# Five reorderings in one graph kernel: attention ends, feed-forward halves, neighbour sums by tile, wide gate products, a buffer of its own for the fourth norm's rows

**Profile.** The page is one execution under the profiler, slowest core; times in us unless marked ns, Lnnn a source line. Parts: engine busy times, 40 slices in busy tenths (PEclk is TensorE's granted clock), DMA queues, the critical chain, the costliest instruction groups (busy, mean ns, idle before and its releaser), DMA issues.

```text
span 491.9 us, 5957 instructions
## 1 busy us (share of the span) xinstructions
PE 454.6 (92%) x2107; PEld 333.7 (68%) x2107; DVE 309.4 (63%) x580; ACT 192.4 (39%) x265; POOL 164.3 (33%) x107
## 2 busy tenths in 40 slices
PE   3999997688869899889899999999999999999996
PEld 2456543334446778768678888888888888888865
DVE  5999845999975995877696223813361336142865
ACT  5878716546120531152351235222522342236240
POOL 3000141112242984539150433434342444145200
PEclk9999999999979999989998999999999999999999
DMA  8760000000030125202220023202321222220002
GB/s 267 205 225 1 1 1 23 0 1 0 1 107 0 52 94 198 85 1 107 88 83 4 0 98 139 95 12 87 120 88 71 87 107 85 87 85 1 0 1 85
DMA packets 22474, 34.34 MB, mean 70 GB/s; under 512 B 5680, under 2 KB 5936, under 8 KB 22448
## 3 DMA queue, kind: packets, MB, share of 16 engines
q1 hardware_dynamic: 22160, 33.85, 20.2%
q10 hardware_dynamic: 288, 0.13, 0.1%
HBM read 32.93 MB, written 1.05 MB: 69 GB/s over the span
## 4 chain that ended last, share of the span: by engine, by line
PE 70%; DVE 17%; POOL 5%; issue 3%; ACT 3%; DMA 1%; SPq 0%; POOLq 0%; DVEq 0%
PE ps L1177 15%; PE ps L1179 15%; PE ps L1178 15%; PE ps L1246 6%; PE ps L1239 4%; PE ps L1206 3%; PE ps L1205 3%; DVE rsum L894 3%; PE ps L1232 3%; DVE e_sb L375 2%; DVE stats L721 2%; POOL x_sb L479 1%; POOL w_lo L455 1%; DMA x_sb<-in_x 1%; DVE half_sum L891 1%
## 5 line engine op out<-in xcount | busy, mean ns | idle before, releaser
L454 POOL TENSOR_TENSOR w_lo<-w_stage,w_hi 128x1024 fp32r<-128x1024 f32 x22 | 52.7, 2394 | 137.7 <-ACT w_hi L530 137.7
L530 ACT ACTIVATE w_hi<-w_stage 128x2048 fp32r<-128x2048 f32 x23 | 44.0, 1911 | 73.0 <-PE ps L1179 73.0
L455 POOL TENSOR_TENSOR w_lo<-w_stage,w_hi 128x1024 fp32r<-128x1024 f32 x22 | 57.3, 2606 | 0.0
L1177 PE MATMUL ps<-w_hi,hid_hi 128*128 128x512 f32 x128 | 49.8, 389 | 0.0
L1178 PE MATMUL ps<-w_lo,hid_hi 128*128 128x512 f32 x128 | 49.8, 389 | 0.0
L1179 PE MATMUL ps<-w_hi,hid_lo 128*128 128x512 f32 x128 | 49.8, 389 | 0.0
L1086 DVE TENSOR_SCALAR tmp<-ps,bl 128x512 f32<-128x512 f32 x16 | 12.0, 751 | 52.1 <-ACT hid_hi L672 52.1
L1177 PE MATMUL ps<-T_hi,w_hi 128*128 128x512 f32 (+1 forms) x112 | 41.7, 372 | 1.8 <-DVE T_lo L751 1.4
L1178 PE MATMUL ps<-T_lo,w_hi 128*128 128x512 f32 (+1 forms) x112 | 40.7, 364 | 0.0
L1179 PE MATMUL ps<-T_hi,w_lo 128*128 128x512 f32 (+1 forms) x112 | 40.7, 363 | 0.0
L792 DVE TENSOR_SCALAR one_src<-iota_n,edge_m,edge_w 128x256 f16 x128 | 35.1, 399 | 0.0
(11 more groups left out here) (211 smaller groups left out, 1052.0 us busy)
## 6 DMA issues: line engine op xcount, KB each, us to landing
w_stage<-in_L_gnn_Wr SPq DMA_DIRECT2D x8, 1024.0 KB, 5.3
w_stage<-in_L_gnn_Wl SPq DMA_DIRECT2D x8, 1024.0 KB, 5.3
w_stage<-in_L_gnn_W SPq DMA_DIRECT2D x5, 1024.0 KB, 6.3
x_sb<-in_x SPq DMA_DIRECT2D x4, 256.0 KB, 3.7
w_q<-in_L_gnn_Wq SPq DMA_DIRECT2D x1, 1024.0 KB, 7.5
w_k<-in_L_gnn_Wk SPq DMA_DIRECT2D x1, 1024.0 KB, 10.0
w_v<-in_L_gnn_Wv SPq DMA_DIRECT2D x1, 1024.0 KB, 5.5
w_o<-in_L_gnn_Wo SPq DMA_DIRECT2D x1, 1024.0 KB, 8.9
```

Of the source, the lines that this page charges most:

```text
L454: gp.tensor_tensor(w_lo[s][:, 0:2], stage[s][:, 0:2], f32(w_hi[s][:, 0:2]), ALU.subtract)
L455: gp.tensor_tensor(w_lo[s][:, 2:4], stage[s][:, 2:4], f32(w_hi[s][:, 2:4]), ALU.subtract)\
L530: nc.scalar.activation(w_hi[u % 2][:], stage[u % 2][:], ACT.Copy).then_inc(hi_made, 1)
L1177: nc.tensor.matmul(goal, a_hi, b_hi, start=start, stop=False, **kw)
```

**Timings so far.**

| | before |
|---|---|
| median of 3 executions | 494.54 us (494.07 to 494.81) |
| the profiled execution, its own time | 493.78 us |
| its span in the trace | 491.9 us |
| granted TensorE clock, mean | 0.985 of full speed |
| busy: TensorE / VectorE / ScalarE / GpSimd | 92% / 63% / 39% / 33% |
| chain of waits that ended last: TensorE / VectorE / GpSimd | 70% / 17% / 5% |
| step of a run of 128x512 split products, start to start | 0.23 us |

**Computes.**

```python
# layer 0: masked attention over the edges (8 heads of 64, softmax over axis 1), then a feed-forward part
q, k, v = h @ Wq + bq, h @ Wk + bk, h @ Wv + bv
scores = where(adj == 0, -1e9, q @ k / sqrt(64)); attn = softmax(scores, axis=1)
h1 = layer_norm(h + (attn @ v) @ Wo + bo, g1, be1)
y = layer_norm(h1 + relu(h1 @ W1 + b1) @ W2 + b2, g2, be2)
# layer 1: mean of the neighbours
y = h @ wc + segment_sum((h @ wn)[dst], src) / counts + bias
# layer 2: mixture of 4 experts, the 2 with the largest gates are taken
gates = softmax(h @ gate_W + gate_b)
aggr = segment_sum(h[src], dst) / deg          # the same for all experts in their first step
e_out = relu(sage(relu(sage(h, Wl[e,0], bl[e,0], Wr[e,0])), Wl[e,1], bl[e,1], Wr[e,1]))
# layer 3: normalised graph convolution with self loops
y = relu(segment_sum((h @ W + b)[src] * coef, dst))
```

**Modification.**

- Attention start: the values product of 16 matmuls is cut into parts that are issued at other places, the scores of step 1 are issued behind the centring of step 0, the wait on `ct_ready` goes, and in steps 0 and 1 (DIRECT = 2) the maximum reads the second group of scores directly from PSUM and VectorE makes the whole sum over heads, with GpSimd's half of it dropped in step 1. Two of the four additions of the values' bias move behind later work.
- Attention end: output projection tile 2 is issued ahead of the transpositions of tiles 0 and 1, and the norm's powers on GpSimd ahead of the power for the degrees; VectorE works on norm tile 2 between tiles 1 and 3.
- Feed-forward: the transpositions of tiles 2 and 3 are issued inside the first half; GpSimd splits W1B and W2A between row additions.
- Neighbour sums (layer 1) are issued tile by tile, with all four count tiles of one output tile in a row.
- Layer 2: the high and low rows of the fourth norm have their own buffer (`R4_hi`, `R4_lo`), and ScalarE's wait for all four neighbour sums goes; GpSimd's later expert splits wait for the last transposed low part. The gate logits are computed transposed, by 8 products with 512 moving columns into `gate_rows`, and turned back and summed by 4 small products with `fold`.

```diff
+    R4_hi = place("R4_hi", [P, NT, D], F32R, rVZ + 2 * MAT)
+    R4_lo = place("R4_lo", [P, NT, D], F32R, rVZ + 3 * MAT)
     tmp = place("tmp", [P, NT, D], F32, rEP)
     z_hi = place("z_hi", [P, NT, D], F32R, rEP + MAT)
...
     bl0 = little("bl0", [P, EXPERTS, DT])
     gate_b = little("gate_b", [P, EXPERTS])
     gate_w = little("gate_w", [P, DT, EXPERTS])
-    gw_hi = little("gw_hi", [P, DT, EXPERTS], F32R)
-    gw_lo = little("gw_lo", [P, DT, EXPERTS], F32R)
+    gw = little("gw", [P, DT, 2 * EXPERTS], F32R)
+    gw_hi, gw_lo = gw[:, :, 0:EXPERTS], gw[:, :, EXPERTS:2 * EXPERTS]
     scalars = little("scalars", [P, 2])
...
         def v_bank(t):
-            return (1, 2, 3, 0)[t]
+            return (2, 3, 1, 0)[t]
...
             gp.wait_ge(ct_ready, 1)
-            for k in range(DT):
+            for k in range(DT - 1):
                 split_lo_tile(W1A, k)
-            for i in range(1, STEPS):
+            gp.wait_ge(sums_made, 1)
+            split_lo_tile(W1A, DT - 1)
+            for i in range(DIRECT, STEPS):
...
             gp.wait_ge(prob_done, 2 * STEPS)
             add_row(BO, 2, h_sb, bo_added)
             add_row(BO, 3, h_sb, bo_added)
+            rstd_of(LN1)
+            gp.wait_ge(h_ready, NT)
+            split_lo(W1B)
+            gp.memset(ones[:], 1.0).then_inc(ones_made, 1)
             gp.wait_ge(pow_ask, 1)
             gp.tensor_tensor(isd[:], deg_1[:], half_neg.to_broadcast([P, NT]), ALU.pow).then_inc(pow_made, 1)
-            rstd_of(LN1)
-            for t in range(NT):
-                gp.wait_ge(tr_done, tr_no(T1, t))
+            gp.wait_ge(tr_done, tr_no(T1, NT - 1))
+            add_row(B2, 0, h_sb, b2_added)
+            split_lo(W2A)
+            for t in range(1, NT):
                 add_row(B2, t, h_sb, b2_added)
-            gp.memset(ones[:], 1.0).then_inc(ones_made, 1)
-            split_lo(W1B)
+            split_lo(W2B)
             for t in range(NT):
                 add_row(BETA2, t, x_sb, be2_added)
-            split_lo(W2A)
-            split_lo(W2B)
             split_lo(WN)
             for k, t in ln_order[2 * NT:4 * NT]:
                 power(ln_no(k, t))
...
+            gp.wait_ge(tr_lo, split_no(T4, NT - 1))
             for u in range(FIRST_EXPERT + 1, W_LAST + 1):
                 split_lo(u)
...
             coarse_scores(0, 0)
-            coarse_scores(0, 1)
-            coarse_scores(1, 0)
             for i in range(STEPS):
                 exponentials(i)
-                if i + 1 < STEPS:
+                if i == 0:
+                    coarse_scores(1, 0)
+                if DIRECT <= i + 1 < STEPS:
                     coarse_scores(i + 1, 1)
                 if i == NT + 1:
                     attended_out(0)
...
             split_hi(FIRST_EXPERT)
             split_hi(FIRST_EXPERT + 1)
-            act.wait_ge(gamma_done, NT)
             for t in range(NT):
                 normalise(LN4, t, h_sb, x_sb, ACT.Relu)
                 act.wait_ge(ln_out, ln_out_no(LN4, t))
-                nc.scalar.activation(R_hi[:, t, :], h_sb[:, t, :], ACT.Copy).then_inc(hr_hi_made, 1)
+                nc.scalar.activation(R4_hi[:, t, :], h_sb[:, t, :], ACT.Copy).then_inc(hr_hi_made, 1)
                 if t >= 1:
                     transposed_hi(T4, 0, t - 1)
             transposed_hi(T4, 0, NT - 1)
             for j in range(DT):
                 act.wait_ge(agg_sum, j + 1)
                 nc.scalar.activation(agg_hi[:, j, :], tmp[:, j, :], ACT.Copy).then_inc(agg_hi_made, 1)
+                if j == 0:
+                    act.wait_ge(gate_rows_done, 1)
+                    nc.scalar.activation(gate_rows[0:2 * EXPERTS, :], ps[0:2 * EXPERTS, 3, :], ACT.Copy)\
+                      .then_inc(gate_rows_out, 1)
             act.wait_ge(gexp_ask, 1)
             nc.scalar.activation(gate[:], logit[:], ACT.Exp).then_inc(gexp_done, 1)
...
                 if i >= 1:
                     v.wait_ge(max_done, i)
-                nc.vector.tensor_tensor(s_max[:], s_bf[:, 0:4], s_bf[:, 4:8], ALU.max).then_inc(max_read, 1)
+                if i < DIRECT:
+                    v.wait_ge(coarse_made, i + 1)
+                    v.wait_ge(score_done, 2 * (i + 1))
+                    nc.vector.tensor_tensor(s_max[:].rearrange("p (w b) n -> p w b n", w=2),
+                                            s_bf[:, 0:4].rearrange("p (w b) n -> p w b n", w=2), group_scores(i, 1),
+                                            ALU.max).then_inc(max_read, 1)
+                else:
+                    v.wait_ge(coarse_made, 2 * i)
+                    nc.vector.tensor_tensor(s_max[:], s_bf[:, 0:4], s_bf[:, 4:8], ALU.max).then_inc(max_read, 1)
                 v.wait_ge(max_read, i + 1)
                 link(nc.vector.tensor_tensor(s_max[:, 0:2], s_max[:, 0:2], s_max[:, 2:4], ALU.max))
                 if i >= 1:
                 nc.vector.tensor_tensor(m_bf[:], s_max[:, 0], s_max[:, 1], ALU.max).then_inc(max_done, 1)
             maxima(0)
-            values_in(NT - 1)
             for i in range(STEPS):
                 e = e_bufs[i % E_BUFS]
-                if i + 1 < STEPS:
+                if 1 <= i < STEPS - 1:
                     maxima(i + 1)
+                if i == 1:
+                    values_in(3)
                 v.wait_ge(exp_done, 2 * (i + 1))
...
                 else:
                     link(nc.vector.tensor_tensor(half_sum[:, 0:2], e[:, 4:6], e[:, 6:8], ALU.add))
-                    v.wait_ge(pool_half, i)
+                    v.wait_ge(pool_half, i - DIRECT + 1)
                     link(nc.vector.tensor_tensor(half_sum[:, 0:2], half_sum[:, 0:2], pool_sum[:], ALU.add))
                 nc.vector.tensor_tensor(r, half_sum[:, 0], half_sum[:, 1], ALU.add).then_inc(sums_made, 1)
+                if i == 0:
+                    maxima(1)
+                    values_in(2)
                 v.wait_ge(sums_made, i + 1)
...
             h1_finish(0)
             h1_finish(1)
+            h1_start(2)
             transposed_lo(T1, None, 0)
             transposed_lo(T1, None, 1)
-            h1_start(2)
+            h1_finish(2)
             h1_start(3)
-            h1_finish(2)
             h1_finish(3)
...
             v.wait_ge(cols_in, 16 * (5 + EXPERTS))
-            link(nc.vector.tensor_copy(gw_hi[:], gate_w[:]))
-            nc.vector.tensor_tensor(gw_lo[:], gate_w[:], f32(gw_hi[:]), ALU.subtract).then_inc(gate_split, 1)
+            link(nc.vector.tensor_copy(gw_hi, gate_w[:]))
+            nc.vector.tensor_tensor(gw_lo, gate_w[:], f32(gw_hi), ALU.subtract).then_inc(gate_split, 1)
+            nc.vector.tensor_tensor(fold[:], ident[:, 0:EXPERTS], ident[:, EXPERTS:2 * EXPERTS], ALU.add)              .then_inc(gate_split, 1)
...
                 v.wait_ge(hr_hi_made, t + 1)
-                nc.vector.tensor_tensor(R_lo[:, t, :], h_sb[:, t, :], f32(R_hi[:, t, :]), ALU.subtract)\
+                nc.vector.tensor_tensor(R4_lo[:, t, :], h_sb[:, t, :], f32(R4_hi[:, t, :]), ALU.subtract)\
                   .then_inc(hr_lo_made, 1)
...
-
-                for k in range(DT):
+            def plain_rows_tile(bank, t, src, w, done, steps=(0, 1, 2, 3)):
+
+                for k in steps:
                     last = nc.tensor.matmul(ps[:, bank, :], src[:, k, col(t)], w[:, k, :], start=k == 0,
                                             stop=k == DT - 1)
-                last.then_inc(done, 1)
...
+
+            def values_part(t, *steps):
+                plain_rows_tile(v_bank(t), t, T_sb, w_v, v_done, steps)
             def plain_columns_tile(bank, j, w, done):
                 groups += ready
             pe.wait_ge(q_made, PAIRS)
             pe.wait_ge(raw_in["v"], 16)
-            plain_rows_tile(v_bank(0), 0, T_sb, w_v, v_done)
-            plain_rows_tile(v_bank(1), 1, T_sb, w_v, v_done)
+            values_part(0, 0, 1, 2, 3)
+            values_part(1, 0, 1)
             pe.wait_ge(total_ask, 1)
             nc.tensor.matmul(ps[0:1, 7, 0:1], checked[:, 0:1], one_col, start=True, stop=True).then_inc(total_done, 1)
-            plain_rows_tile(v_bank(2), 2, T_sb, w_v, v_done)
+            values_part(1, 2, 3)
+            values_part(2, 0)
             pe.wait_ge(flag_made, 1)
...
                     pe.wait_ge(neg_made, 1)
-                    pe.wait_ge(ct_ready, 1)
                 elif n == 2:
-                    pe.wait_ge(v_made, NT - 1)
+                    pe.wait_ge(v_made, 2)
                 elif n > 2:
                     pe.wait_ge(exp_done, n - 2)
                 q = slice(half * HN, (half + 1) * HN)
...
             scores(0, 1)
-            plain_rows_tile(v_bank(3), 3, T_sb, w_v, v_done)
-            scores(1, 0)
+            values_part(2, 1, 2)
...
                     plain_rows_tile(wo_bank(0), 0, att_sb, w_o, wo_done)
                 centre(i, 0)
                 centre(i, 1)
+                if i == 0:
+                    scores(1, 0)
+                if i == 1:
+                    values_part(3, 0)
                 if i >= 2:
```

(105 more changed lines are left out.)

**Predicted.** With TensorE busy 92% of the span, gains could come only from its gaps, dropped products and the VectorE-paced attention. 3.5 + 6.8 + 3.5 + 3.1 = 16.9 us, less a little for new waits, gave 478.0 us, range 474.0 to 484.0.

**After the run.** The edit saved 3.2% of the run time.

The kernel after takes 479.43 us (median of 4 executions, 478.85 to 480.14) against 494.46 us of the kernel before beside it (494.07 to 494.81). The ratio is 0.9684, with a 95% interval of 0.965 to 0.9717: 15.0 us less. The profiled execution has a span of 478.1 us and a mean granted clock of 0.988. The two profiled executions differ by 13.8 us and not by 15.0, since the one before (493.78 us) was faster than its median and the one after (479.94 us) slower.

What follows compares the result with a forecast made beforehand.

Steps and rivals of the forecast that it cites:

- the second stage: Attention end into feed-forward: projection tile 2 in TensorE's norm gap, transpositions inside the first half, earlier weight splits; 6.8 us.
- Attention start: Scores to first centring: without the 3.70 us values tile between them, probabilities of step 1 end 3.5 us earlier.
- The first half of the step: Attention start: with the values tile gone from ahead of the first centring, first exponentials start about 4 us earlier.
- The term for what VectorE gives back: Attention start: VectorE loses some by reading f32 scores from PSUM and making the whole head sum in step 1.
- the assumption that the later steps keep their pace of 7.35 us: Attention after step 1: the VectorE-bound steps keep their pace, so the 3.5 us stay.
- Attention end and feed-forward part: From the 3.92 us norm gap on: first half 4.3 us earlier, waits 1.5 us, weight splits 1 us; 6.8 us.
- Fourth norm: First transposition to gate products, 12 us for 9 us of work: earlier first sums and no shared buffer save 3.5 us.
- Gates: Gate logits: 48 products take 5.3 us, 8 wide and 4 small ones 2.2 us; 3.1 us less.
- The strongest way to the other side: Gate chain stalls hidden tiles; late feed-forward split weights each hold TensorE 8 us or more; 496 us, slower 0.03.

**Why the prediction was right, and which of its terms were off.**

The prediction was 478.0 us for a kernel that took 479.43 us, as a sum of four stages worth 3.5, 6.8, 3.5 and 3.1 us, 16.9 us together, of which 15.0 us came. That the total came so close is in part luck: the second stage brought more than its term, and two losses that the sum did not have took the surplus back.

The main cause of the measured gain is at the attention's end. There TensorE had idled 3.92 us for a norm; the change puts one output projection tile, some 3.4 us of work, into that gap. With this tile alone put back behind the gap the kernel took 485.41 us, 6.0 us more than 479.43 us, and 5.3 us of that stand in this place of the traces, the largest single share of the 15.0 us. With the restored gap filled by products of the same size that nothing uses, the kernel took 482.64 us. So the gain of that one move is two things: in the traces 3.3 us of work moved into idle time, and about 2 us that the gap cost by itself. The rest of the 2.8 us between the two runs lies at a later place, where the one execution was at half clock for longer than the other. With the gap empty the granted clock was 0.50 (1.2 instead of 2.4 GHz) for 5.6 us behind it, and with the gap filled it stayed at 1.00. The Trainium skill, TensorE: Matmul & The Clock Gate, section "What's actually happening", says that the throttled clock is the default and that activity releases it; the traces agree, with 0.50 behind the empty gap and 1.00 behind the filled one.

Point by point:

- Attention start. Predicted were 3.5 us, by taking a 3.70 us product for the attention's values away from ahead of the first centring of the scores. The last attended values end 2.2 us earlier in the traces, and with the old start put back the kernel took 481.83 us, 2.4 us more. The first half of the step held: the first exponentials start 4.95 us earlier. The term for what VectorE gives back was too small: it waited 1.76 us for the last part of that values product, which now lies inside step 1, spent 0.69 us on its bias there, and its whole sum over the heads took some 0.5 us more, so that the probabilities of step 1 started 2.75 us earlier and not 3.5. Then the assumption that the later steps keep their pace of 7.35 us failed in one of them, which took 7.95 us, since its scores ran at half clock behind a gap of 2.58 us.
- Attention end and feed-forward part. Predicted were 6.8 us: 4.3 us by filling the gap, 1.5 us by moving transpositions into the first half of the feed-forward product, 1 us by earlier weight splits. Up to the first feed-forward product 5.9 us were gained, more than 4.3, because the sum had no term for the half clock that left with the gap. Of the 5.9 us, 0.6 us stayed when the tile alone was put back; they belong to other moves of this stage. Up to the first product with the second weights 3.1 us followed, against 2.5; no run put these two moves back, so they rest on the traces alone. Then 2.0 us were given back in a step that the prediction did not see: VectorE made the degree diagonals so late that TensorE waited 1.97 us. The change had moved four row additions on GpSimd from ahead of a weight split to behind it. The split already lay beside VectorE's short instructions before the change (2.29 and 2.31 us for two that take 0.17 us alone) and had cost TensorE nothing; with the additions beside the rest of them, all ten took 10.2 instead of 6.2 us. With split and additions held back until the diagonals were made, the two took 0.17 us each, the wait was gone, and the kernel took 476.29 us; 2.0 of these 3.1 us stand at that place in the traces. The Trainium skill, SBUF — State Buffer, section "Who interferes with whom", says that VectorE in a mode that uses both of its port pairs, which a tensor_scalar can enter, excludes GpSimd from the pair that they share, and that whichever issues first holds it for the whole instruction while the other fully blocks. The trace agrees, since the two stalled instructions, both tensor_scalar, end at 176.21 and 178.57 us and the splits beside them at 176.19 and 178.55 us; that they ran in such a mode no run here shows.
- Fourth norm. Predicted were 3.5 us from the order of the neighbour sums, a buffer of its own for the norm's rows and later splits of the experts' weights: 3.0 us in the traces, and 2.7 us when all three were put back together (482.13 us). Which of the three carries it stays open.
- Gates. Predicted were 3.1 us by counting products, 48 narrow ones at 0.11 us against 8 wide ones at 0.23 us and 4 small ones. The traces give 3.5 us up to the first expert product, and 0.5 us more in the expert's first half: the kernel before lost 1.5 us there at half clock behind the narrow products, and the 4 small products, for which the sum had 0.4 us, take 1.0 us. With the narrow products put back into the new kernel it took 485.04 us, 5.6 us more, since there the clock fell in the midst of them. The sum had the number of products right and no term for the clock.
- Further, 1.1 us of lead were lost around the third norm, where the clock was at half for about twice as long as before, from 200.5 to 207.3 us. The new order of the instructions need not bring that: in the run with the filled gap the same instructions, with the same waits of 1.06 and 1.78 us, met the shorter stretch and took 28.2 us from the norm's first transposition to the first neighbour sum, as in the kernel before, and not 29.1 us. What decides between the two stays open.

The four single returns add to 6.0 + 5.6 + 2.7 + 2.4 = 16.7 us, more than 15.0 us: the narrow products cost 5.6 us in the new kernel, where the clock falls earlier among them, against some 4 us in the traces of before and after. The strongest way to the other side that the prediction named was two stalls of 8 us or more, and 496 us; two of 8 us on top of 478.0 us would be 494 us. Both were real but small: behind the gate chain, which VectorE now finishes late, TensorE idled once for 0.51 us and lost 0.8 us of lead, and late split weights held it once, for 0.41 us, where before the change they did twice, for 0.35 and 0.73 us.

**What to carry to other kernels.**

A gap of a few microseconds on TensorE should be costed twice: the idle time itself, and the half-speed stretch behind it, read from the granted clock of that stretch; here the second was more than half of the first (about 2 and 3.3 us). Two single traces can differ by 1 us or more only because one met a half-speed stretch and the other did not, so a difference should be located before it is put down to an edit. When work on GpSimd is moved, look at which VectorE instructions will then run beside it, and how much time they have to spare: short instructions that had been slow without harm became late when more of GpSimd's work came beside them. Count small matmuls with few moving columns as more than their own time, and check the clock behind them.

**What the runs showed of the hardware that was not expected.**

- TensorE's clock fell to half while it was busy without a break, in a run of products with 4 moving columns: at 247.4 us, 2.6 us after the first of them, their step went from 0.11 to 0.21 us, and it was back at full speed only at about 257.7 us, 5.2 us into products of 512 columns. In the kernel before, with the same 48 products, it fell 5.2 us after the first.
- The same program does not always meet the low clock. The kernel after and the five kernels whose program is the same up to the attention's step 3 all had the gap of 2.57 or 2.58 us ahead of that step. In five of these six profiled executions the clock fell to 0.50 for some 3 us there; in the sixth, the kernel whose weight split waits for the degree diagonals, it stayed at 1.00. Of the four executions of the kernel after, two had a mean granted clock of 0.993 and took 478.9 us, and two had 0.988 and 0.989 and took 479.9 and 480.1 us.
- A wait of 1.97 us ahead of the degree products was followed by a granted clock of 1.00 in four kernels and by some 3 us of 0.50, worth 1.6 us, in two, those with the projection tile put back.
